# Delta layer: no mask on the gram, lanes kept transposed, one key and query tap split between ScalarE and GpSimd, projections moved up a turn

## The edit

The gram product is no longer masked on GpSimd; instead ScalarE copies only the lower blocks of the product `gs`. The lanes are kept transposed, and GpSimd cuts them to their strict part; ScalarE makes the transposed copy at the end in place of VectorE. For the query and the keys' first two groups (24 of 56 projected blocks) ScalarE does two taps, the second into a tile of its own, `ytap`; VectorE adds one tap to each of the two tiles, and GpSimd adds the two. The fills of these nine projections and the two exponentials move to the last chunk of the turn before (`q + 2` where the loop is in turn `q`), the lanes begin in the second chunk, and the first chunk's block products of the next turn take the same places in the last chunk that the others have in theirs.

```diff
+    FILLS = [("p",) + f for f in CONV]
+    RING = FILLS[0:9] + [("e", 0), ("e", 1), ("dec",)] + FILLS[9:13] + GRAM[0:2] + FILLS[13:14] + GRAM[2:4] \
+        + FILLS[14:15] + GRAM[4:8] + FILLS[15:21]
...
@@ GpSimd
-            def off_blocks(q, z, c):
-                ...
-                pool.tensor_tensor(a, a, blockmask[:].unsqueeze(1).broadcast_to([R, H, R]), ALU.mult).then_inc(seq["mask_done"], 1)
+            def strict_part(q):
+                pool.wait_ge(seq["lane"], now(q, 1, NLANE))
+                pool.affine_select(out=lanes[:], in_=lanes[:], compare_op=ALU.is_ge, fill=0.0, base=-1, pattern=[[-1, C], [1, C]],
+                                   channel_multiplier=0).then_inc(seq["strict"], 1)
+            def add_taps(lo, hi, q, z):
+                for i in range(lo, hi):
+                    ...
+                    a = y[(g + z) % 2][:, k0:k0 + nb, :]
+                    pool.tensor_tensor(a, a, y1[:, k0:k0 + nb, :], ALU.add).then_inc(seq["added"], 1)
@@ ScalarE
+                if i in SPLIT:
+                    ...
+                    for k in range(nb):
+                        ins = act.activation(y1[:, k0 + k, :], bank[i % 2][:, k * XW + HALO - 1:(k + 1) * XW - 1], ACT.Copy,
+                                             scale=cw[:, g * H + k0 + k, TAPS - 2:TAPS - 1])
...
+            def inverse_lanes(q):
+                act.wait_ge(seq["lane"], now(q, NLANE, NLANE))
+                act.activation(lanes[:].rearrange("p (i c) -> p i c", c=C), dtl.rearrange("p (c i) -> p i c", i=C), ACT.Copy).then_inc(seq["dl_done"], 1)
... in the loop, last chunk (z, q2 = q + 2):
+                            inverse_lanes(q1)
+                            first_tap(0, q2, z)
+                        for s in range(2):
+                            copy_g(s, n + 1)
+                            first_tap(1, q2, z)
+                            silu(6, q1, z1)
                         copy_w(n)
+                            first_tap(2, q2, z); first_tap(3, q2, z); silu(0, q2, z); first_tap(4, q2, z)
                         mean_squares(n)
+                            squares(q2, z); first_tap(5, q2, z); first_tap(6, q2, z); silu(1, q2, z)
                         natural_keys(...)
+                            first_tap(7, q2, z); first_tap(8, q2, z); exponentials(E0 and E0 + 1, q2, z)
@@ VectorE
-                dve.tensor_tensor(ly, ly, lanemask[:], ALU.mult).then_inc(seq["lane"], 1)
...
+            def taps(i, q, z):
+                for shift in range(2 if i in SPLIT else 1, TAPS):
... in the loop, last chunk:
+                            natural_lengths(q1, z1)
+                            taps(0, q2, z); taps(1, q2, z)
+                            block_terms()
+                            taps(2, q2, z); taps(3, q2, z)
+                            state(n); outputs(n)
+                            taps(4, q2, z); taps(5, q2, z)
+                            block_inverse()
+                            taps(6, q2, z); taps(7, q2, z)
+                            gated(n, c)
+                            taps(8, q2, z)
                             dve.wait_ge(seq["wo_psum"], now(q))
@@ TensorE, every chunk; block_products waits for ring_in, the DMAs into dd and dt
                         from_state(n, z, c)
+                        if c == 3:
+                            fills(0)
+                        for s in range(2):
+                            block_products(s, n + 1, nq, nz, nc1)
+                        fills(*((12,), (24, 25), (), (1,))[c])
+                        (transpose_values, updates, second_products)
+                        fills(*((13, 14), (26, 27), (29,), (2, 3))[c])
                         to_state(n, z, c)
+                        (inverse_products)
+                        fills(*((16, 17, 18), (28,), (30,), (4, 5))[c])
+                        (transpose_keys)
+                        fills(*((19, 20), (), (31,), (6, 7))[c])
                         transpose_outputs(n, q, c)
+                        fills(*((21, 22, 23), (), (), (8,))[c])
                         (in the last chunk: the output product)
+                            fills(E0, E0 + 1)
```

More of the change, by code:

```diff
@@ L620, in delta_attention_layer @@
     NPROJ = len(PROJ)
-    STEPS0 = {i: 2 * sum(RING[k][3] for k in PROJ if k < i) for i in PROJ}
-    NSTEPS = 2 * NCONV
+    SPLIT = [i for i in PROJ if RING[i][1] < 3]
+    NADD = len(SPLIT)
+    WHOLE = [i for i in PROJ if i not in SPLIT]
+    STEPS0 = {i: 2 * sum(RING[k][3] for k in WHOLE if k < i) for i in WHOLE}
+    NSTEPS = 2 * sum(RING[k][3] for k in WHOLE)
     LAST = {RING[i][1]: i for i in PROJ}
-    LANE0, LANES, NLANE = 5, 60, 68
-    RL = 96
+    LANE0, LANES, NLANE = 4, 60, 66
+    FIRST = 0
     with ExitStack() as ctx:
@@ L899, in _ @@
                     decayed_state(n + 1, z, 1)
-                    pool.wait_ge(seq["fill"], now(q1, 3, NF))
+                    pool.wait_ge(seq["fill"], now(q1, E0 + 2, NF))
                     decay_rows(z, b + 1)
                     normalized(n + 1, z, 1)
+                    strict_part(q1)
+                    key_lengths(q1)
                     decayed_state(n + 2, z, 2)
-                    off_blocks(q1, 1 - z, 0)
-                    key_lengths(q1)
                     normalized(n + 2, z, 2)
                     decayed_state(n + 3, z, 3)
-                    for c in range(1, NCH):
-                        off_blocks(q1, 1 - z, c)
+                    add_taps(0, 4, q + 2, z)
                     normalized(n + 3, z, 3)
+                    add_taps(4, E0, q + 2, z)
         @block.scalar
@@ L931, in first_tap @@
                     act.wait_ge(seq["silu_done"], now(q, g - 1, 7))
-                if g < 2 and k0 == 0:
+                if g == 1 and k0 == 0:
                     act.wait_ge(seq["silu_done"], before(q, 7))
+                if g == 0 and k0 == 0 and q is not FIRST:
+                    act.wait_ge(seq["silu_done"], before(q, 7) - 1)
                 if i == V0:
@@ L956, in squares @@
                 act.wait_ge(seq["silu_done"], now(q, 1, 7))
+                act.wait_ge(seq["lane"], before(q, NLANE))
                 act.activation(sqq, kq[z][:, :, :, R:P], ACT.Square).then_inc(seq["sq_done"], 1)
@@ L968, in natural_keys, with queries_and_keys @@
                 ins.then_inc(S["kd_done"][s], 1)
[L970 to L985, removed]
-                    first_tap(i, q, z)
[L987 to L994, removed]
+            def queries_and_keys(q, z):
+                for i in range(0, E0):
+                    first_tap(i, q, z)
+                    if i == 3:
+                        silu(0, q, z)
+                        squares(q, z)
+                    if i == 6:
+                        silu(1, q, z)
+                for i in (E0, E0 + 1):
+                    exponentials(i, q, z)
+            queries_and_keys(FIRST, 0)
+            exponentials(DEC, 0, 0)
+            silu(2, 0, 0)
+            for i in (12, 13, 14, 15):
+                first_tap(i, 0, 0)
+            silu(3, 0, 0)
+            for i in (18, 21, 26):
+                first_tap(i, 0, 0)
+            silu(4, 0, 0)
+            for i in (27, 28, 29):
+                first_tap(i, 0, 0)
+            silu(5, 0, 0)
+            for i in (30, 31):
+                first_tap(i, 0, 0)
+            silu(6, 0, 0)
+            inverse_lanes(0)
             for s in range(2):
@@ L1064, in _ @@
                         if c == 0:
-                            prepare_keys(q1, z1, 8, 11)
-                        if c == 2:
-                            prepare_values(q1, z1, 27, 29)
+                            first_tap(21, q1, z1)
+                        if c == 3:
+                            first_tap(7, q2, z)
+                            first_tap(8, q2, z)
+                            for i in (E0, E0 + 1):
+                                exponentials(i, q2, z)
         @block.vector
@@ L1073, in _, with tap @@
             dve.tensor_scalar(wo[:], wo[:], rmsw[:, 0:1], None, ALU.mult).then_inc(wo_done, 1)
-            def tap(i, q, shift, k):
+            def tap(i, q, z, shift, k):
                 _, g, k0, nb = RING[i]
-                if shift > 1:
+                split = i in SPLIT
+                if split:
+                    if shift == 2 and k == 0:
+                        dve.wait_ge(seq["tap0"], now(q, PROJ.index(i) + 1, NPROJ))
+                elif shift > 1:
                     dve.wait_ge(seq["tap_step"], now(q, STEPS0[i] + (shift - 2) * nb + k + 1, NSTEPS))
@@ L1081, in tap @@
                 blk = g * H + k0 + k
-                a = y[g % 2][:, k0 + k, :]
+                a = (y1 if split and shift == 2 else y[(g + z) % 2])[:, k0 + k, :]
                 ins = dve.scalar_tensor_tensor(out=a, in0=bank[i % 2][:, k * XW + HALO - shift:(k + 1) * XW - shift],
                                                scalar=cw[:, blk, TAPS - 1 - shift:TAPS - shift], in1=a, op0=ALU.mult, op1=ALU.add)
-                if shift < TAPS - 1:
```

(135 more changed lines are left out.)

233 lines of the change are left out of this document (104 added, 129 removed).

## What the kernel has to compute

```python
def _short_conv(x, w):                      # four taps along the tokens
    xp = jnp.pad(x, ((0, 0), (3, 0), (0, 0)))
    return silu(sum(xp[:, i:i + t, :] * w[:, i] for i in range(4)))
q = _short_conv(x @ Wq, conv_q).reshape(b, t, 8, 128)
k = _short_conv(x @ Wk, conv_k)             # 3 keys a token, 8 heads, 128 wide
v = _short_conv(x @ Wv, conv_v)             # 3 values a token
beta = 2.0 * sigmoid(x @ Wb)
g = -exp(A_log) * softplus(x @ Wa + dt_bias)
q = _l2norm(q) * d ** (-0.5); k = _l2norm(k)
def step(S, inp):                           # over the tokens
    S = S * exp(gt)
    for i in range(3):
        kS = einsum('bhd,bhde->bhe', ki, S)
        S = S + bi * (ki[..., None] * (vi - kS)[:, :, None, :])
    return S, einsum('bhd,bhde->bhe', qt, S)
o = o * rsqrt(mean(o * o) + 1e-5) * rms_weight * silu(x @ Wg)
x = x + o @ Wo + the expert layer's output
```

## The kernel as it stood

| | before |
|---|---|
| time, median of 3 (lowest, highest) | 6551.99 us (6544.96, 6557.14) |
| profiled execution: its own time, its span | 6567.4 us, 6565.7 us |
| TensorE matmul, busy | 4676.5 us (71%) |
| VectorE, busy | 4048.1 us (62%) |
| ScalarE, busy | 2254.8 us (34%) |
| GpSimd, busy | 989.4 us (15%) |

### Its profile

How to read it: one execution, slowest core, us unless ns; L and a number is a source line. 1 busy time by engine, 2 the same in 40 slices (tenths; PEclk the granted TensorE clock), 3 DMA queues, 4 the chain that set the end, 5 groups by cost and what they waited for, 6 DMA issues and landing times. The chain is left out here.

```text
span 6565.7 us, 104349 instructions
## 1 busy us (share of the span) xinstructions
PE 4676.5 (71%) x33090; PEld 3889.5 (59%) x33090; DVE 4048.1 (62%) x12366; ACT 2254.8 (34%) x6417; POOL 989.4 (15%) x943
## 2 busy tenths in 40 slices
PE   7777777637776677676667776667777667776898
PEld 4555555436665566666566666566666556665666
DVE  2333333157777777777777777877777777775211
ACT  2222222224333334433333433333433333443333
POOL 0000000022122121222221212212212212111000
PEclk7677777658888788888788888788888778888999
DMA  0000000010010000000010001010001001001000
GB/s 6 8 5 5 5 5 5 21 44 19 17 22 17 21 20 20 18 20 19 17 24 19 19 17 22 17 24 19 19 17 22 17 22 21 19 18 42 14 10 11
DMA packets 377339, 115.69 MB, mean 18 GB/s; under 512 B 333873, under 2 KB 365498, under 8 KB 376162
## 3 DMA queue, kind: packets, MB, share of 16 engines
q1 hardware_dynamic: 376810, 109.32, 7.5%
HBM read 61.24 MB, written 48.01 MB: 17 GB/s over the span
## 5 line engine op out<-in xcount | busy, mean ns | idle before, releaser
L1083 DVE SCALAR_TENSOR_TENSOR l_y<-l_bank,l_cw,l_y 128x128 f32<-128x128 f32 x5544 | 1574.2, 342 | 696.1 <-ACT l_y L937 696.1
L1338 PE MATMUL l_bank<-l_xb,l_wp 128*128 128x131 f32 x3696 | 728.2, 351 | 777.0 <-DVE l_y L1083 777.0
L1338 PEld LDWEIGHTS l_bank<-l_xb,l_wp 128*128 128x128 f32 x3696 | 619.4, 248 | 881.4 <-DVE l_y L1083 844.7
L937 ACT ACTIVATE l_y<-l_bank,l_cw 128x128 f32<-128x128 f32 x1848 | 540.5, 368 | 608.8 <-PE l_bank L1338 604.7
L341 DVE TENSOR_REDUCE l_mx<-l_bank 128x2 f32<-128x384 f32 (+1 forms) x192 | 115.5, 601 | 621.4 <-PE l_bank L409 621.4
L881 POOL TENSOR_TENSOR l_mse<-l_ms,l_qeps 128x2 f32<-128x2 f32 x128 | 24.9, 194 | 3080.7 <-ACT l_bank L1017 3080.7
L1416 PE MATMUL l_bank<-l_nrhs,l_nt 128*96 128x128 f32 x2048 | 305.6, 313 | 192.8 <-DVE l_nrhs L1198 192.8
L1129 DVE TENSOR_TENSOR l_ysq<-l_ysq,l_tmp 96x30 f32<-96x30 f32 (+14 forms) x990 | 430.9, 435 | 14.4
L1126 DVE TENSOR_TENSOR l_tmp<-l_ysq 96x30 f32<-96x30 f32 (+14 forms) x990 | 398.0, 402 | 8.9
L1416 PEld LDWEIGHTS l_bank<-l_nrhs,l_nt 128*96 128x96 f32 x2048 | 284.6, 194 | 199.4 <-DVE l_nrhs L1198 199.3
L1358 PE MATMUL l_bank<-l_dt,l_gs 128*96 128x96 f32 x2064 | 225.6, 268 | 184.4 <-DVE l_vn L1161 143.6
(11 more groups left out here) (241 smaller groups left out, 9045.5 us busy)
## 6 DMA issues: line engine op xcount, KB each, us to landing
diag_dram<-l_at SPq DMA_DIRECT2D x99, 128.0 KB, 3.1
l_lanes<-diag_dram SPq DMA_DIRECT2D x33, 384.0 KB, 3.2
dinv_dram<-l_lanes SPq DMA_DIRECT2D x33, 384.0 KB, 3.0
dinv_t_dram<-l_exd SPq DMA_DIRECT2D x33, 384.0 KB, 3.2
l_dd<-dinv_dram SPq DMA_DIRECT2D x390, 32.0 KB, 1.9
l_dt<-dinv_t_dram SPq DMA_DIRECT2D x390, 32.0 KB, 1.9
l_wp<-in_w_proj SPq DMA_DIRECT2D x1, 4096.0 KB
moe_w<-in_w_t SPq DMA_DIRECT2D x2, 2048.0 KB
```

The costliest lines, as they stand in the source:

```text
L937: ins = act.activation(y[g % 2][:, k0 + k, :], bank[i % 2][:, k * XW + HALO:(k + 1) * XW], ACT.Copy, scale=cw[:, g * H + k0 + k, TAPS - 1: ...
L1083: ins = dve.scalar_tensor_tensor(out=a, in0=bank[i % 2][:, k * XW + HALO - shift:(k + 1) * XW - shift], scalar=cw[:, blk, TAPS - 1 - shift ...
L1338: ins = pe.matmul(out[:, k * XW:(k + 1) * XW], wp[:, blk * P:(blk + 1) * P], xb[z][:], start=True, stop=True)
```

## A guess before measuring

It took VectorE's program order as the bound: some 15 us a turn gained, some 20 us of waits added, so 5 us a turn slower over 32 turns, 160 us, giving 6700 us, range 6320 to 6880.

## On the chip

New time over old: 1.0778, so slower.

The change made the kernel slower: 7067.36 us (median of 4, 7055.33 to 7074.5) against 6554.57 us (median of 4), a ratio of 1.0778, 95% interval 1.0753 to 1.0804.

A forecast was written before the change was run, and what follows sets the result against it.

The forecast's parts named there:

- The removed work on VectorE: Per turn on VectorE: taps 6.8 us, lane mask 1.2, a copy about 1, lane steps no longer slowed by GpSimd some 4.
- The wait at the turn's start: VectorE's wait of 8.3 us at the turn's start loses the exponentials and shrinks to about 6 us.
- The trip through DRAM: Last chunk: early block product comes 9.1 us after the lanes' write; VectorE has about 4 us of work, 8 to 9 idle.
- The waits behind it: Last chunk: nine projections in line cost another 8 us; exponentials' products before the next state product, 3 us at turn's end.
- The split taps: Last chunk: 48 ScalarE passes, 14 us, in line; VectorE's two taps shorter than ScalarE's two; within another 8 us of waits.
- The other side: TensorE and ScalarE run ahead through last chunk; waits 8 us, not 20; turn loses 7 us or more, 6330 us; faster 0.37.

## Afterwards

### Why the prediction was right in its direction and wrong in its size

The main cause: in the last chunk of each turn TensorE's program puts the next turn's block products (the products that combine the inverted 32x32 blocks) ahead of this turn's updates and of eight of nine projections. Their operands are just then on the way through DRAM. With only the order of that chunk changed, so that updates, state products and four projections stand ahead of the block products, the kernel took 6340.27 us instead of 7067.36 us. The forecast was 6700 us, at most 6880 us.

The direction and the main wait were foreseen. The step that failed is the size of the waits behind it: 8 us were written, and 11.7 us came. That is a little over a third of the 9.9 us between the 5 us a turn of the forecast and the 14.9 us measured; smaller errors went the same way. Per turn:

- **The removed work on VectorE.** The forecast was some 13 us a turn: 6.8 us of taps, 2.2 us of mask and copy, 4 us of lane steps that GpSimd had slowed. VectorE is busy for 10.5 us less: some 5.8 us of taps, 2.2 us of mask and copy, and 1.8 us of lane steps. With the mask and the lanes changed alone (6386.99 us, 5.3 us a turn less) the lane steps did give back the 4 us, 24.9 to 20.8 us a turn. In the changed kernel they took 23.1 us: they begin a chunk earlier there, and the trace shows them beside two of GpSimd's passes over the state and not one, at 0.7 to 1.1 us a step.
- **The wait at the turn's start.** It was said to shrink from 8.3 to about 6 us. The first taps of the turn waited 7.5 us before in the mean of 21 turns, and wait 6.0 us now. This was right.
- **The trip through DRAM.** The forecast was 8 to 9 us of idle VectorE, because TensorE meets the block products early. The trace shows a wait of 9.84 us on TensorE and 10.14 us on VectorE; with the order kept and the trip started 8 us earlier the kernel took 6742.89 us, 10.1 us a turn less. This step was right.
- **The waits behind it: the term that was mis-sized.** The prediction put "another 8 us of waits" for nine projections in line and "3 us at the turn's end". VectorE's idle time in the last chunk grew from 8.3 to 30.2 us; without the long wait of 10.2 us that is 11.7 us more, for the 8 us. The wait before the first residual of the next turn grew from 1.7 to 5.5 us, 3.8 us for the 3 us. Two things in it were not priced. The key transposes stand between projections 5 and 6, where TensorE waits 5.47 us for VectorE's inverse, so projection 6, and ScalarE's and VectorE's work on it, start late: VectorE then waits 4.57 and 3.33 us for taps. And TensorE's clock is low for much of the chunk, at 0.64 in the mean over the turns, where the order with late block products has 0.85; the output product took 3.78 us for 2.05 us.
- **A wait that was left out.** VectorE waits 2.0 us a turn for GpSimd's cut of the lanes to their strict part. The prediction has no term for it.
- **The split taps.** They were put into that line, and they do cost there: with one tap on ScalarE throughout the kernel took 6900.96 us, 5.2 us a turn less. But they are not a cause of their own. With late block products the kernel takes 6340.27 us with them and 6369.39 us without.
- **The other side.** The way to 6330 us was named as TensorE and ScalarE running ahead through the last chunk. They can't in the order of the change, but with late block products the same work does, at 6340.27 us. That the figures are so close is in part luck: 15 us of gain less 8 us of waits were written, and the turn there has 10.9 us less work and 2.7 us more idle time.

The Trainium skill (PSUM — Partial Sum Buffer, Engine vs sequencer instructions) says that matmuls start and complete in program order. The trace agrees: the second projection started at 3473.3 us, only after the block products that had waited 9.84 us, though its inputs and bank were free: moved ahead of them, in the kernel of 6811.08 us, it ran before the wait, in one stretch with the first projection.

The Trainium skill (TensorE: Matmul & The Clock Gate, What's actually happening) has two states of the clock, 1.2 and 2.4 GHz, set by how busy the array has been. The trace agrees: 0.50 in the stretch with 1.3 us of products in 11 us, 0.99 in one with 8.2 us in 10 us, and the same output product at 3.78 us or 2.05 us.

What stays open is how the other 12.6 us a turn between 6742.89 and 6340.27 us split up. They hold what was left of the wait for the DMAs, 1.9 us, the key transposes' place, the place of the other products and the clock; no run separates them.

### What to carry to other kernels

On an engine that runs in order, place a product that waits for a round trip by the trip's measured length, not by symmetry with the other iterations: here the order of the first three chunks cost 22.7 us a turn in the fourth, the one whose operands had just left. Ask what stands behind it in the same program: with a projection and the updates moved ahead of the block products, and two copies on ScalarE moved back, the kernel took 6811.08 us, 8.0 us a turn less, although TensorE still stood there for 7.9 us. And try the halves of a change alone: the mask and the lanes by themselves were worth 2.5% (6386.99 us), and the other half was a small gain as well once its order was right (6340.27 us).

### What the runs showed of the hardware that was not expected

- GpSimd's work slows a VectorE step with two inputs in SBUF, and not one that reads a bank: beside the mask a step of 220 elements took 1.87 us, and 0.39 us with the mask gone, while the taps between such steps stayed at 0.34 us. The Trainium skill (Advanced Engine Details and Errata, GPSIMD Details) says that GpSimd shares a read and a write interface with VectorE, in conflict with VectorE instructions with two SBUF inputs; this trace agrees.
- A copy that transposes 96x1024 elements in the free dimension took ScalarE 1.97 us, where VectorE's copy of the same size took 1.03 us before. It stands in front of the second of the two writes, which was issued 1.9 us after the first; before, the second came 1.0 us after the first.
